# The first layer's activation written in place into PSUM, with both half-precision splits reading it there

## The edit

The activation's output goes to the place in PSUM that it was read from. The high split reads it there, for all four chunks of shared units too: ScalarE's `last_high`, which did one chunk of those, is dropped with its semaphore. The low split reads the same PSUM place and the high part in SBUF. The up step waits for the low split of two units before, where it waited for that unit's activation.

```diff
-        gel = flow[:, 0:2 * FC * TILE].rearrange("p (b n) -> p b n", b=2)
-        gel4 = gel.rearrange("p b (f n) -> p b f n", f=FC)
+        hidden_ps = [pre_ps[:, p].rearrange("p a (b n) -> p (a b) n", b=2) for p in range(2)]
...
             def unit_up(u, par, x_hi, x_lo, n, col):
-                done(eng, s_gelu, u - 1)
+                done(eng, s_hlo, u - 1)
...
             def gelu(u, par, n, col):
-                done(eng, s_hlo, u - 1)
                 for f in range(FC):
                     if f % 2 == 0:
                         done(eng, s_pre[f // 2], u + 1)
-                    last = nc.scalar.activation(gel[:, par, f * TILE:f * TILE + n],
-                                                pre_ps[:, par, f // 2, (f % 2) * TILE:(f % 2) * TILE + n], ACT.Gelu,
+                    chunk = hidden_ps[par][:, f, 0:n]
+                    last = nc.scalar.activation(chunk, chunk, ACT.Gelu,
                                                 bias=b1[:, bass.ds(col + f, 1)], scale=down[:, 0:1])
                 last.then_inc(s_gelu, 1)
-            def last_high(u, par):
-                done(eng, s_y_mm, u - 1)
-                done(eng, s_gelu, u + 1)
-                nc.scalar.activation(hhi[:, par, FC - 1, 0:2 * T], gel4[:, par, FC - 1, 0:2 * T], ACT.Copy,
-                                     scale=up[:, 1:2]).then_inc(s_last_high, 1)
...
                         gelu(u, 1 - par, 2 * T, (E + 1 - par) * FC)
-                        last_high(u, 1 - par)
...
-            def hidden(par, n, chunks=FC):
-                return (v[:, par, 0:chunks, 0:n] for v in (gel4, hhi, hlo))
-            def split_high(u, par, n, shared):
-                g, high, _ = hidden(par, n, FC - 1 if shared else FC)
+            def hidden(par, n):
+                return hidden_ps[par][:, :, 0:n], hhi[:, par, :, 0:n], hlo[:, par, :, 0:n]
+            def split_high(u, par, n):
+                g, high, _ = hidden(par, n)
                 done(eng, s_y_mm, u - 1)
                 done(eng, s_gelu, u + 1)
                 nc.vector.tensor_scalar(high, g, up[:, 1:2], None, ALU.mult).then_inc(s_hhi, 1)
-            def split_low(u, par, n, shared, j):
+            def split_low(u, par, n):
                 g, high, low = hidden(par, n)
                 done(eng, s_hhi, u + 1)
-                if shared:
-                    done(eng, s_last_high, j * 2 + par + 1)
                 nc.vector.scalar_tensor_tensor(low, g, up[:, 1:2], high, ALU.mult, ALU.subtract).then_inc(s_hlo, 1)
```

More of the change, by code:

```diff
@@ L250, in build @@
         s_gelu, s_hhi, s_hlo = sem("gelu_done"), sem("hidden_high"), sem("hidden_low")
-        s_last_high = sem("shared_last_high")
         s_y_mm, s_ysh = sem("unit_outputs"), sem("shared_added")
@@ L1287, in dve_step @@
                     if kind1 is not None:
-                        split_high(p * 2 + 2 + par, par, 2 * T if shared else TILE, shared)
+                        split_high(p * 2 + 2 + par, par, 2 * T if shared else TILE)
                     if kind0 == "shared" and par == 1:
@@ L1299, in dve_step @@
                     if kind1 is not None:
-                        split_low(p * 2 + 2 + par, par, 2 * T if shared else TILE, shared, n1)
+                        split_low(p * 2 + 2 + par, par, 2 * T if shared else TILE)
             units(dve_step, -2, 1)
```

## The computation

```
hs = gelu(einsum('td,nfd->ntf', t, sw1) + sb1)          # two shared experts, F = 512, D = 128
shared = einsum('ntf,ndf->td', hs, sw2) + sb2.sum(axis=0)
top_v, top_i = top_k(softmax(t @ gate_w.T + gate_b), 2)
hr = gelu(einsum('td,efd->etf', t, rw1) + rb1)          # eight routed experts
oe = einsum('etf,edf->etd', hr, rw2) + rb2
out = shared + einsum('etd,te->td', oe, cw)
```

## Where the time went without the edit

| what | value |
|---|---|
| time, median of 3 runs | 724.37 us (722.71 to 725.32) |
| profiled execution | 727.74 us, span 725.9 us |
| busy: TensorE, VectorE, ScalarE, GpSimd | 634.2, 549.4, 506.3, 429.7 us |
| chain that ended last | GpSimd 38%, TensorE 30%, issue 12%, VectorE 12%, DMA 5% |
| of it, scatter (L490) and gather (L499) | 21% and 15% of the span |
| routed unit near 521 us: first matmul of the up step, end of its four activations | 521.65 us, 524.64 us |
| the first gather after the routed pairs, the last one's end | 584.56 us, 715.06 us |
| gathers in the tail, three in a row from 628.70 us | 2.30, 1.32, 1.19 us |

### Its profile

One profiled execution on the slowest core, in us unless ns is written; L12 is line 12 of the kernel. 1 busy time (PEld: TensorE's weight loads), 2 busy tenths in 40 slices (PEclk: granted clock), 3 DMA queues, 4 the chain that ended last, 5 costly groups with the idle time before them and its releaser, 6 DMA issues.

```text
span 725.9 us, 19246 instructions
## 1 busy us (share of the span) xinstructions
PE 634.2 (87%) x6893; PEld 544.9 (75%) x6893; DVE 549.4 (76%) x1070; ACT 506.3 (70%) x1015; POOL 429.7 (59%) x350
## 2 busy tenths in 40 slices
PE   6849999999997698899999806999999999999862
PEld 4527676767765587789999705999999999999852
DVE  1438898888886479968888703889999989999663
ACT  1836787656554676878888704888888888888750
POOL 1421212121266777888868871688888068888883
PEclk9969999999988799999999957999999999999995
DMA  9754646421111111134444312454444232222222
GB/s 347 211 123 124 204 134 205 141 86 44 47 27 28 37 43 33 41 98 130 130 121 125 87 44 83 117 131 126 131 124 129 64 104 53 61 64 50 62 57 53
DMA packets 95617, 72.95 MB, mean 100 GB/s; under 512 B 20387, under 2 KB 90723, under 8 KB 95270
## 3 DMA queue, kind: packets, MB, share of 16 engines
q1 hardware_dynamic: 73664, 53.75, 25.2%
q0 software_dynamic: 20704, 16.95, 9.6%
q10 hardware_dynamic: 1158, 1.02, 0.4%
HBM read 38.15 MB, written 33.26 MB: 98 GB/s over the span
## 4 chain that ended last, share of the span: by engine, by line
POOL 38%; PE 30%; issue 12%; DVE 12%; DMA 5%; ACT 1%; ACTq 1%; POOLq 0%; DVEq 0%
POOL x_slots L490 21%; POOL rows_all L499 15%; DVE flow L1061 4%; PE y_ps L559 3%; PE pre_ps L699 3%; PE pre_ps L697 3%; PE y_ps L713 3%; PE pre_ps L698 3%; PE y_ps L711 3%; PE y_ps L712 3%; PE pre_ps L634 2%; DMA gatew<-in_gatew 2%; PE xp_ps L622 2%; DVE st L1024 1%; PE xp_ps L726 1%
## 5 line engine op out<-in xcount | busy, mean ns | idle before, releaser
L924 ACT ACTIVATE flow<-pre_ps,b,down 128x256 f32<-128x256 f32 (+1 forms) x576 | 276.6, 560 | 35.6 <-DVE flow L1246 15.7
L499 POOL DMA_INDIRECT rows_all<-y_slots,pos x128 | 199.3, 1557 | 79.5 <-DMA y_slots<-flow 41.1
L711 PE MATMUL y_ps<-whi,flow 128*128 (+1 forms) x1152 | 208.3, 224 | 13.7 <-DVE flow L1246 13.7
L490 POOL DMA_INDIRECT x_slots<-rows_all,pos x128 | 180.1, 1407 | 52.4 <-issue 44.3
L712 PE MATMUL y_ps<-wlo,flow 128*128 (+1 forms) x1152 | 206.4, 222 | 0.0
L713 PE MATMUL y_ps<-whi,flow 128*128 (+1 forms) x1152 | 206.2, 222 | 0.0
L1246 DVE SCALAR_TENSOR_TENSOR flow<-flow,up 128x1024 f16<-128x1024 f32 (+1 forms) x144 | 182.3, 1266 | 0.4
L1239 DVE TENSOR_SCALAR flow<-flow,up 128x1024 f16<-128x1024 f32 (+1 forms) x144 | 117.2, 814 | 48.6 <-ACT flow L924 31.4
L711 PEld LDWEIGHTS y_ps<-whi,flow 128*128 128x128 f16 (+1 forms) x1152 | 135.1, 117 | 20.2 <-DVE flow L1246 15.7
L712 PEld LDWEIGHTS y_ps<-wlo,flow 128*128 128x128 f16 (+1 forms) x1152 | 135.3, 117 | 0.9
L713 PEld LDWEIGHTS y_ps<-whi,flow 128*128 128x128 f16 (+1 forms) x1152 | 135.2, 117 | 0.0
(11 more groups left out here) (178 smaller groups left out, 1109.5 us busy)
## 6 DMA issues: line engine op xcount, KB each, us to landing
x_slots<-zeros SPq DMA_DIRECT2D x40, 256.0 KB, 5.0
xr_in<-x_slots SPq DMA_DIRECT2D x80, 128.0 KB
y_slots<-flow SPq DMA_DIRECT2D x80, 128.0 KB, 2.4
flow<-in_x SPq DMA_DIRECT2D x8, 750.0 KB, 5.2
h_all<-in_x SPq DMA_DIRECT2D x12, 375.0 KB, 4.6
out<-h_all SPq DMA_DIRECT2D x16, 250.0 KB
rows_all<-in_rw SPq DMA_DIRECT2D x1, 2048.0 KB, 12.6
x_slots<-rows_all,pos POOLq DMA_INDIRECT x128, 3.1
```

Of the source, the lines that this page charges most:

```text
L490: nc.gpsimd.indirect_dma_start(x_slots[h], bass.IndirectOffsetOnAxis(ap=pos[0:T, b, k:k + 1], axis=0), rows_all[0:T, b, :], None).then_inc ...
L499: nc.gpsimd.indirect_dma_start(gat[0:T, g % GBUF, b, k, :], None, y_slots[h], bass.IndirectOffsetOnAxis(ap=pos[0:T, g * GROUP + b, k:k + 1 ...
L711: nc.tensor.matmul(dsts[t], h, hi, start=first and f == 0, stop=False)
L924: last = nc.scalar.activation(gel[:, par, f * TILE:f * TILE + n], pre_ps[:, par, f // 2, (f % 2) * TILE:(f % 2) * TILE + n], ACT.Gelu, bia ...
```

## On the chip

New time over old: 1.0089, so slower.

The changed kernel takes 731.06 us in the median (730.75 to 731.33, 4 runs) against 724.85 of the kernel before in the same rounds (722.71 to 726.13): a ratio of 1.0089, interval 1.0063 to 1.0114. It is slower by about 6 us, where 716 us was forecast. The measured time lies inside the range that was given, 702 to 737 us, but on the other side of the kernel before.

What follows compares the result with a forecast made beforehand. TensorE was taken to pace two-layer units, GpSimd the stages between and behind. Second part from 424 to 565 us, then 141 for shared pairs and 8 for combines and output: span 714 against 726, so 716 us, range 702 to 737.

Steps and rivals of the forecast that it cites:

- The tail: 22 shared pairs at the end: about 6.4 us each, 141 us in all, no longer bound by gathers.
- The second part: Second routed part, 22 pairs with early combines: about 6.5 us each, 140 us, from near 424 to 565 us.
- GpSimd is relieved: GpSimd's transfers: about 1.2 us each throughout, so the second scatter ends near 407 us, not 432.
- The high split's size: VectorE's high split, read from PSUM at the low split's rate: 0.4 to 0.5 us more a unit.
- The first shared units: Units before the first routed part: they lose 7 us.
- The ring in pairs without a combine: Matmul to activation, high split, output, low split, semaphores: 5.95 us a routed pair; first routed part loses 4 us.
- The gap's worth: TensorE's wait for the second scatter, about 414 to 440 us: this 26 us gap closes.
- refilling: After the gap: the second part starts near 424 us without refilling; this saving was called uncertain.
- The strongest way to slower: GpSimd not relieved, second part starts at 440; longer ring adds 14 us there, 7 behind: near 740 us (slower: 0.23).

## Looking back

### Why the prediction was wrong

Main cause of the measured outcome: the in-place activation closes TensorE's wait for the second scatter, worth 29.6 us against the undisturbed pace of 2.875 us a unit, and slower units eat all of it and a little more (5.5 us in the first shared units, 10.9 in the first routed part, 17.0 in the second: 33.4). Units are slower because PSUM is held until the low split has read it, which puts TensorE in a ring with VectorE, and because VectorE's high split takes 1.28 us from PSUM instead of 0.75 to 0.86 from SBUF and takes over ScalarE's chunk. The tail of 146 us changed its limit, from the gathers to VectorE, and kept its length. Loosening these costs in the changed kernel (731.1 us) shows them: 724.6 us with four buffers instead of two for the split's high and low parts, 715.4 with half of the shared units' high split on ScalarE, 707.3 with both, where the kernel before took 724.3 to 726.5 in the same rounds. The second part's 17.0, the largest of the losses, stayed at 15.9 to 16.3 in all three.

- **GpSimd is relieved: right.** The prediction had 1.2 us a transfer and the second scatter's end near 407 us; the trace has 1.18 and the last transfer from 407.1 to 408.2 us (in the kernel before it ended at 437.7, not near 432 as the prediction had it). The Trainium skill (SBUF — State Buffer, "Who interferes with whom") says that a VectorE instruction with at most one SBUF input, outside the two-port modes, does not contend with GpSimd; the trace agrees, with 1.18 us for the transfers of the second scatter. It also says that one with two SBUF inputs contends with a GpSimd instruction that reads SBUF: the kernel before with the high split as a product of two SBUF tensors had gathers of 2.42 and 2.94 us. In the kernel before, the transfer at 369.83 us ended 1.05 us after the low split (two SBUF inputs) that it began under. What the high split alone held is not separated.

- **The high split's size: right.** 0.4 to 0.5 us more a unit were forecast; 1.28 against 0.75 undisturbed and 0.86 in the mean is 0.4 to 0.5. The Trainium skill (VectorE: DVE Perf Modes, "Why PSUM operands drop a tier") says that fp32 from PSUM is held to the 1x rate, one element a cycle; the trace agrees in that the split of 1024 columns took 1282 ns from PSUM, as long as the low split beside it (1276), and 0.75 us undisturbed from SBUF.

- **The first shared units: near.** 7 us were forecast as lost and 5.5 measured. The up step's new wait alone, put into the kernel before, made this stage 6.0 us longer and a slower high split alone 6.8, both more than the two together, so the two costs do not add there, and which of them sets it is open.

- **The ring in pairs without a combine: wrong, and the first failed step.** The prediction ran it over the activation, 5.95 us a pair and 4 us lost in the first part. The trace has 6.35 in the mean (6.42 in the pair that was taken apart), and 10.9 us lost. The closing wait was another: the high split needs its hidden buffer back from the down step of two units before, and TensorE does the up step, which waits for the low split, ahead of that down step. With four buffers instead of two for the split's parts, the wait moved to the activation, the pair fell from 6.35 to 6.13 us (means of 31 outputs) and the time from 731.1 to 724.6 us. What is left over 5.95 lies in the small terms: one such pair in that trace (6.12 us) has 0.39 us between the steps where 0.2 was forecast, and its low split holds the PSUM place to its end, 1.27 us and not 1.17; its way from first matmul to activation is 2.87 us and not 3.0.

- **The gap's worth: wrong, and the second failed step.** The prediction credited the 26 us gap and, on top, 11 us of "refilling" behind it. TensorE's work behind the gap was not refilling: in the kernel before only 32 of the first part's 36 tile outputs had started by 412.5 us, and the rest came after 440 us. Its forecast of the second part's end (565 us, against 577 before) is its own costs of 7 + 4 + 14 less a credit of 37; measured, the credit is 29.6. Even that is more than 26 us of standstill: after these 26 us nearly idle TensorE's granted clock was 0.50 from 440 to 445 us, the lower of its two levels (1.2 GHz of 2.4), and the 34th output came 5.29 us after the 33rd, where 2.875 was the pace. The two failed steps are most of the miss. The second part ended 3.7 us later than before (582.88 against 579.17) where 12 us earlier was forecast; of these 16 us, 7 are the first part's ring, 7 the gap's credit and 3 the second part, less 1.5 in the first units.

- **The second part: right in kind, 3 us short.** 14 us were forecast and 17.0 measured. A pair with a combine takes 6.59 us (6.5 forecast), against 5.74 before. The up step's new wait alone, put into the kernel before, made it 6.15 and the stage 8.2 us longer; a slower split alone 5.97 and 3.6 us. In the ring the split's extra 0.4 to 0.5 us come on top of the wait: 6.59 is 0.44 more than 6.15. Over the stage's 21.5 pairs that is 9.5 us, and with the wait's 8.2 an estimate of 17.7, near the 17.0.

- **The tail: right in size and in the gathers, not in the limit.** 6.4 us a shared pair, not bound by gathers, was forecast; 6.35 was measured. The last gather now ends at 693.7 us, 35 us before the end (before at 716.55, 9 us before it). But the prediction's 6.4 was the ring, with VectorE not the limit, and the trace has VectorE busy for 29.69 of 30 us: that both come to the same number is luck. Both the prediction and the trace leave the tail's length as it was. With half of the shared units' high split on ScalarE a pair took 5.89 us and the tail 11 us less.

- **The strongest way to slower: not what happened.** It had GpSimd unrelieved and 740 us. The relief came, and the longer ring and VectorE's load paid it away at 731.

### What to carry to other kernels

When a buffer's release moves to a later consumer, write down every ring that the new wait closes, through each engine's own order and through the other buffers' releases, and take the longest; here it was not the one over the new wait's nearest producer. A gap in an engine is worth the stall against the undisturbed pace, counted in finished units, and what follows the gap may be delayed work rather than refilling. Moving an operand to PSUM can free GpSimd and load VectorE at once: count both, and look which of them sets each stage.

### What was not expected of the hardware

Two-input VectorE instructions on SBUF, back to back, slowed GpSimd's indirect transfers from 1.19 to 2.42 and 2.94 us, where the high split of the kernel before was made a product of two SBUF tensors. In the kernel before itself, where the high split has one input and is fast, transfers took from 1.2 up to 2.42 us beside the splits. The slowed gathers ended 1.06 us after the product under which they waited. The combines, which also have two SBUF inputs but last only 0.34 us each, left the gathers of the changed kernel at 1.18 to 1.33 us, 1.19 in the mean.
